# Multiplications of a constant in TensorE's waits, unrolled loops and evenly cut projection pieces in a kernel of two transformer blocks

## The diff under test

A new helper multiplies a constant tile into a PSUM bank that nobody reads. TensorE runs it ahead of waits and at ends of blocks in the short stages, and in the last batch of the second cross attention. The hardware loops become straight code. The keys' pieces are cut into 402, 400, 400 and 399 columns instead of 512, 512, 512 and 65, and the values' 13 chunks go in 8 pieces instead of 7, so a batch has 16 pieces in 16 half steps. The rows of a finished batch are folded one step later, the values of a batch's first pair come behind the piece beside them, and ScalarE's copies of the next context are halved and spread over four steps.

```diff
+def keep_busy(pe, m, bank, n):
+
+    half = m.ident[:, :].bitcast(BF16)
+    for _ in range(n):
+        pe.matmul(bank[:, 0:2 * P], half[:, 0:P], half, start=True, stop=True)
...
-def layer_norm(nc, m, tag, src, dst, dstT, affine=None, start=None):
+def layer_norm(nc, m, tag, src, dst, dstT, affine=None, start=None, busy=0):
...
                     pe.wait_ge(m.const_loaded, m.const_n)
+                    keep_busy(pe, m, idle, busy)
                     for t in range(TT):
                         pe.wait_ge(done, t + 1)
                         for c in range(KC):
                             pe.transpose(pT[:, c, P * t:P * t + P], dst[:, t, P * c:P * c + P],
                                          m.ident[:, :]).then_inc(turned, 1)
+                    keep_busy(pe, m, idle, 6 if busy else 0)
...
-        def bodies(eng, body):
-
-            body(0, True, False)
-            with eng.Fori(1, B // 2 - 1) as i:
-                body(i * 2, False, False)
-            body(B - 2, False, True)
+        def bodies(body):
+
+            for b in range(0, B, 2):
+                body(b, b == 0, b == B - 2)
...
+                keep_busy(pe, m, idle, 8)
...
+        idle = pD[:, 0, :]
...
+                keep_busy(pe, m, idle, 18)
...
+                keep_busy(pe, m, idle, 12)
...
+                    keep_busy(pe, m, pg, 12)
                     pe.wait_ge(kn_done, 1)
                     for c in range(KC):
                         for t in range(TT):
                             mm = pe.transpose(pkv[:, c, P * t:P * t + P], kn[:, t, P * c:P * c + P], m.ident[:, :])
                         mm.then_inc(kt_mm, 1)
+                    keep_busy(pe, m, pg, 6)
...
-        layer_norm(nc, m, "lng", o, kn, kT, (m.late["gl_lnw"][:, :], None, "gl"))
+        layer_norm(nc, m, "lng", o, kn, kT, (m.late["gl_lnw"][:, :], None, "gl"), busy=36)
...
+                    keep_busy(pe, m, idle, 38)
                     pe.wait_ge(xs_done, TT)
                     for c in range(KC):
                         for t in range(TT):
                             mm = pe.transpose(pT[:, c, P * t:P * t + P], xs[:, t, P * c:P * c + P], m.ident[:, :])
                         mm.then_inc(turned, 1)
+                    keep_busy(pe, m, idle, 8)
...
+                keep_busy(pe, m, pG[:, 0, :], 12)
...
-        VG = [range(2 * n, min(2 * n + 2, MC)) for n in range(-(-MC // 2))]
-
-        PIECES = [("k", n, j) for n in range(KC) for j in range(len(SEG))] + [("v", n, cs) for n, cs in enumerate(VG)]
+        KEYS = ((0, 402), (402, 400), (802, 400), (1202, M - 1202))
+        VG = [range(0, 2), range(2, 4), range(4, 6), range(6, 7), range(7, 9), range(9, 10), range(10, 12), range(12, MC)]
+
+        PIECES = [("k", n, j) for n in range(KC) for j in range(len(KEYS))] + [("v", n, cs) for n, cs in enumerate(VG)]
         NP = len(PIECES)
-        NKP = KC * len(SEG)
+        NKP = KC * len(KEYS)
...
-        def bodies(eng, body):
-
-
-            body(0, True, False)
-            with eng.Fori(1, B // 2 - 1) as i:
-                body(i * 2, False, False)
-            body(B - 2, False, True)
+            return i if t < T2 and i < NP else None
+
+        def bodies(body):
+
+            for b in range(0, B, 2):
+                body(b, b == 0, b == B - 2)
...
-                with sp.Fori(1, B - 2) as b:
+                for b in range(1, B - 2):
...
-                            piece(b + par + 1, 1 - par, i, pK[:, i % 2, :], 1)
-
-                    for t in range(T2 + 2 if last else T2):
+                        if i is not None and not (last and par > 0):
+                            piece(b + par + 1, (par + 1) % 2, i, pK[:, i % 2, :], 1)
+                        elif last and t >= PAIRS and (t, half) != (PAIRS, 0):
+                            pe.wait_ge(kv_lo, 1 + B * NP)
+                            keep_busy(pe, m, pK[:, half, :], 7)
+
+                    for t in range(T2 + 3 if last else T2):
                         now, before = t < T2, least + 1 <= t <= T2
                         if now:
                             for j in (1, 0):
                                 scores(t, j)
-                        if t - 2 >= least:
+                        if least <= t - 3 and (t - 3) % PAIRS == PAIRS - 1:
+                            fold_rows((t - 3) // PAIRS)
+                        valued = least <= t - 2 < T2
+                        first_pair = (t - 2) % PAIRS == 0
+                        if valued and not first_pair:
                             values(t - 2, 0)
                         if before:
                             turned_scores(t - 1, 0)
                         beside_piece(t, 0)
+                        if valued and first_pair:
+                            values(t - 2, 0)
                         if now:
                             for j in (2, 3):
                                 scores(t, j)
                         if before:
                             turned_scores(t - 1, 1)
-                        if t - 2 >= least:
+                        if valued:
                             values(t - 2, 1)
                         beside_piece(t, 1)
-                        if t - 2 >= least and (t - 2) % PAIRS == PAIRS - 1:
-                            fold_rows((t - 2) // PAIRS)
                         if now:
                             turn_maximum(t)
...
+                    def next_high(par, part, half):
+
+                        if half == 0:
+                            act.wait_ge(kv_mm, 1 + (b + par + 1) * NP)
+                            o, src = high_context(act, c0, b + par + 2, hl[par], part)
+                            act.activation(o[:, 0:HALF], src[:, 0:HALF], ACT.Copy)
+                        else:
+                            hi, src = ((hl[par].ah, c0.stA), (hl[par].bh, c0.stB))[part]
+                            act.activation(hi[:, HALF:M], src[:, HALF:M], ACT.Copy).then_inc(cast, 1)
...
+                        if not last and t % PAIRS in (2, 3, 4, 5):
+                            next_high(t // PAIRS, (t % PAIRS - 2) // 2, t % 2)
                         if before:
                             exponents(t - 1, 0)
                         beside_piece(t, 0)
                         if before:
                             exponents(t - 1, 1)
-                        if not last and t % PAIRS in (2, 3):
-                            par = t // PAIRS
-                            act.wait_ge(kv_mm, 1 + (b + par + 1) * NP)
-                            o, src = high_context(act, c0, b + par + 2, hl[par], t % PAIRS - 2)
-                            act.activation(o, src, ACT.Copy).then_inc(cast, 1)
...
+                    keep_busy(pe, m, idle, 24)
                         pe.wait_ge(x2_done, t + 1)
+                    keep_busy(pe, m, idle, 20)
...
+                    keep_busy(pe, m, idle, 24)
...
+                keep_busy(pe, m, idle, 36)
                 largest(0)
+                keep_busy(pe, m, idle, 8)
                 for t in range(TT):
                     pe.wait_ge(xq_done, t + 1)
                     for c in range(KC):
                         mm = pe.transpose(pT[:, c, tokens(t)], xq[:, t, P * c:P * c + P], m.ident[:, :])
                 mm.then_inc(turned, 1)
+                keep_busy(pe, m, idle, 16)
...
+                keep_busy(pe, m, idle, 12)
                 largest(1)
+                keep_busy(pe, m, idle, 30)
...
-                layer_norm(nc, m, "ln1", m.x, m.xn, m.xnT, start=lambda sp: load_middle(m, d, sp))
+                layer_norm(nc, m, "ln1", m.x, m.xn, m.xnT, start=lambda sp: load_middle(m, d, sp), busy=24)
-                layer_norm(nc, m, "ln2", m.x, m.xn, m.xnT)
+                layer_norm(nc, m, "ln2", m.x, m.xn, m.xnT, busy=24)
-            layer_norm(nc, m, "ln3", m.x, m.xn, m.xnT)
+            layer_norm(nc, m, "ln3", m.x, m.xn, m.xnT, busy=24)
```

More of the change, by code:

```diff
@@ L112, in layer_norm @@
         pT = ps(f"{tag}_pT", [P, KC, BANK])
+        idle = ps(f"{tag}_idle", [P, BANK])
         stats_done, mv_done, std_done, rstd_done, normed, scaled, done, turned, copied = (
@@ L399, in _ @@
                     load_slice0(sp, d, c0, 1, n)
-                bodies(sp, body)
+                bodies(body)
             @block.gpsimd
@@ L427, in _ @@
                     pool.memset(a[:, :, M0:MP], 0.0).then_inc(padded, 1)
-                bodies(pool, body)
+                bodies(body)
                 pool.wait_ge(m.w0_loaded, m.w0_n)
@@ L511, in body @@
                             turn_result(t - LAG - 1)
-                for b in range(0, B, 2):
-                    body(b, b == 0, b == B - 2)
+                bodies(body)
             @block.scalar
@@ L545, in body @@
                                 act.activation(o.rearrange("p o r -> p (o r)"), pV[:, n, :], ACT.Copy).then_inc(uhi_done, 1)
-                bodies(act, body)
+                bodies(body)
             @block.vector
@@ L590, in body @@
```

(39 more changed lines are left out.)

## The program it belongs to

```python
x = x + _L0_xattn_ref(_layernorm(x, axis=-1), ctx_768, ...)   # 16 heads of 64, softmax over 1601 keys
x = x + _L0_attn_ref(_layernorm(x, axis=-1), ...)             # gated linear attention, norm, projection
x = x + _L0_ffn_ref(_layernorm(x, axis=-1), ...)              # 8 experts, the best one for each token
x = x + _L1_xattn_ref(_layernorm(x, axis=-1), ctx_768, ...)   # 16 heads of 16, keys and values from ctx
x = x + _L1_attn_ref(_layernorm(x, axis=-1), ...)             # sigmoid of normalized q.k
x = x + _L1_ffn_ref(_layernorm(x, axis=-1), ...)              # quantized weights and activations, gelu
```

## Baseline

| what | before |
| --- | --- |
| median of 3 timed runs (lowest to highest) | 1126.77 us (1123.83 to 1128.06) |
| the profiled execution's own time | 1120.98 us |
| span of the profiled execution | 1119.2 us |
| TensorE matmul busy | 953.7 us (85%) |
| GpSimd busy | 639.1 us (57%) |
| VectorE busy | 647.2 us (58%) |

### Profiler output for the unedited kernel

One profiled execution on the slowest core, in us unless ns is written; L12 is line 12 of the kernel. 1 busy time (PEld: TensorE's weight loads), 2 busy tenths in 40 slices (PEclk: granted clock), 3 DMA queues, 4 the chain that ended last, 5 costly groups with the idle time before them and its releaser, 6 DMA issues. The chain is left out here.

```text
span 1119.2 us, 25004 instructions
## 1 busy us (share of the span) xinstructions
PE 953.7 (85%) x9476; PEld 659.4 (59%) x9476; DVE 647.2 (58%) x1401; ACT 585.2 (52%) x898; POOL 639.1 (57%) x363
## 2 busy tenths in 40 slices
PE   6789999999999999978866976988886988876766
PEld 2257777777777777755344544665664665654443
DVE  4634555554455554533574755777774776755675
ACT  4545555555555555532724344777574675532646
POOL 4157777777777877440124633987783886663000
PEclk9899999999999999988885988999997999966878
DMA  9189999999999996842201059434433432202000
GB/s 313 47 133 175 178 181 172 173 173 175 173 180 176 176 176 125 132 68 63 103 2 48 12 129 238 113 82 116 115 79 94 112 78 60 57 1 81 1 1 19
DMA packets 243695, 126.70 MB, mean 113 GB/s; under 512 B 223185, under 2 KB 224610, under 8 KB 242402
## 3 DMA queue, kind: packets, MB, share of 16 engines
q1 hardware_dynamic: 243586, 125.16, 53.4%
HBM read 48.81 MB, written 0.52 MB: 44 GB/s over the span
## 5 line engine op out<-in xcount | busy, mean ns | idle before, releaser
L415 POOL TENSOR_TENSOR pl<-prob,ph 128x1604 bf16<-128x1604 f32 x64 | 206.6, 3227 | 130.3 <-ACT ph L538 130.3
L1342 POOL TENSOR_TENSOR x_low<-x_prob 128x1024 bf16<-128x1024 f32 (+1 forms) x128 | 198.9, 1573 | 98.5 <-ACT x_prob L1535 94.0
L493 PE MATMUL pU<-ctx_nh,pth 128*128 128x192 bf16 (+1 forms) x832 | 205.6, 247 | 3.8 <-DMA ptl<-pl 3.7
L531 ACT ACTIVATE prob<-pS,nmax 128x1604 f32<-128x1604 f32 x64 | 102.3, 1598 | 201.0 <-DVE nmax L571 201.0
L493 PE MATMUL pU<-ctx_nh,ptl 128*128 128x192 bf16 (+1 forms) x832 | 205.4, 247 | 0.0
L493 PE MATMUL pU<-ctx_nl,pth 128*128 128x192 bf16 (+1 forms) x832 | 205.4, 247 | 0.0
L465 PE MATMUL pS<-ctx_ah,quA 128*128 128x400 bf16 (+1 forms) x512 | 152.0, 338 | 9.4 <-ACT prob L531 6.1
L564 DVE TENSOR_REDUCE mx<-pS 128x1 f32<-128x802 f32 x128 | 124.8, 992 | 21.9 <-PE pS L473 13.4
L581 DVE TENSOR_SCALAR u<-pU,rinv 128x192 f32<-128x192 f32 x64 | 26.7, 418 | 144.9 <-PE pV L501 142.9
L538 ACT ACTIVATE ph<-prob 128x1604 bf16<-128x1604 f32 x64 | 98.6, 1540 | 6.5 <-ACT prob L531 0.9
L1535 ACT ACTIVATE x_prob<-x_pE 128x1024 f32<-128x1024 f32 x64 | 65.5, 1023 | 61.1 <-PE x_pE L1432 60.8
(11 more groups left out here) (410 smaller groups left out, 2236.9 us busy)
## 6 DMA issues: line engine op xcount, KB each, us to landing
x_ks<-x_kh SPq DMA_DIRECT2D x128, 100.1 KB, 2.2
stN<-in_ctxn SPq DMA_DIRECT2D x24, 288.0 KB, 3.5
x_ks<-x_kl SPq DMA_DIRECT2D x64, 100.1 KB, 2.2
x_stA<-in_ctxT SPq DMA_DIRECT2D x8, 800.5 KB, 5.3
x_stB<-in_ctxT SPq DMA_DIRECT2D x16, 400.2 KB, 7.4
stA<-in_ctxT SPq DMA_DIRECT2D x8, 400.5 KB, 4.2
stA<-in_ctxT SPq DMA_DIRECT2D x8, 400.0 KB, 3.9
stN<-in_ctxn SPq DMA_DIRECT2D x8, 384.0 KB, 3.7
```

The source lines that it names most:

```text
L415: pool.tensor_tensor(pl[:, k, 0:M0], prob[:, k, :], ph[:, k, 0:M0], ALU.subtract).then_inc(lo_done, 1)
L493: mm = pe.matmul(pU[:, 0:DC], pr[0:w, k, n, :], cx[0:w, n, :], start=(n == 0 and a == 0), stop=(n == MC - 1 and a == 2))
L531: act.activation(prob[:, k, :].rearrange("p (n c) -> p n c", n=4), banks[:, :, 0:KW], ACT.Exp, bias=nmax[:, k:k + 1], scale=SCALE, accum_o ...
L1342: pool.tensor_tensor(low[:, k, chunks, :], prob[:, k, chunks, :], high_bits(k, chunks), ALU.subtract).then_inc(low_done, 1)
```

## Forecast, written ahead of the run

TensorE, in a chain of waits and often at low clock, bounds the short stages and last batch; engines share the attention loop's bound. 1126.8 - 11 - 4 - 8 - 14 + 3 = 1093 us, between 1076 and 1111.

## Timing with the edit

The edit saved 4.5% of the run time.

The changed kernel took 1076.37 us, the median of 4 runs (1075.99 to 1078.38); the kernel before took 1127.41 us beside it (1123.83 to 1131.80). The ratio is 0.955 (95% interval 0.951 to 0.959), a gain of 51 us. The forecast was 1093 us, a gain of 34 us; the time lies 0.4 us inside the lower end of the range.

The account below looks back on a forecast made before the run.

Parts of the forecast that it names:

- Hardware loop: Back edge of the second cross attention's loop: TensorE waits 4.2 and 4.5 us, restarts at low clock; straight code removes 11 us.
- The later fold of a finished batch's rows and the more even pieces of the projection: Second cross attention: each batch's fold waits 7.5 us in all; folding one step later, with more even pieces, gains 4 us.
- Short stages: Estimated 70 us of matmuls at the low level; high level gives back some 40%, half on the path: 14 us.
- overruns: Filler bursts mostly fit into the waits; where one overruns it delays the path, costing 3 us in all.
- Last batch of the second cross attention: Steps of 5.0 us should take about 4.0 at the high clock: 5 us gained, 8 us with the tail behind.
- The way to the other side: Clock stays low, bursts take 5 to 8 us, fifteen overruns outweigh loop's gain: 1140 us; slower by over 0.5%: 0.05.

## Afterwards

### Why the prediction was right in its direction and too small in its size

The main cause of the result, and by the traces the largest of four, is TensorE's clock in the short stages. With the fillers (multiplications of the constant) of the short stages left out, and all else of the change kept, the kernel took 1093.48 us; with them 1076.37 us, 17 of the 51 us. In the stretch from 525 to 605 us the granted clock went from 0.73 to 0.92, and the sixteen matmuls of one projection took 3.3 us instead of 5.6. The remaining 34 us are 10 to 12 us of straight code, 10 to 17 us of the new order of steps in the second cross attention, and 4 to 10 us of the fillers in its last batch; the medians of the four parts add up to 47 us, as the kernel before ran 3.6 us faster beside them. The forecast had 34 us in all. That the measured time still lies in its range, by 0.4 us, is the width of the range and not the sum: two terms were too small.

- **Hardware loop, 11 us forecast for its back edge: right.** Straight code alone made the kernel before 10.0 us faster (1123.81 to 1113.86 us), and the loops put back into the changed kernel cost 11.7 us (1088.09 us). It is the back edge: one step takes 13.6 us there, and 5.2 without it. As the forecast had it, the cost is TensorE's waits (4.6 and 2.1 us for nothing that the profile shows, while the other engines wait for TensorE or each other) and then work at the low level, 0.50 over 6 us.
- **The later fold of a finished batch's rows and the more even pieces of the projection, 4 us forecast: the term that was most mis-sized.** From the kernel before with straight code alone to the changed kernel without fillers the time fell by 16.7 us. The forecast counted only the fold's waits for VectorE, 7.5 us in all. In the traces, without the first step of the second cross attention, which took 6.0 to 10.1 us in different executions, the two kernels differ by 10 us. The old fold put back cost 6.1 us. Some 5 of these 10 us lay where the forecast didn't look: with straight code alone, three steps in the middle of the attention took 6.9, 8.0 and 6.9 us instead of 5.3, 6.4 and 5.3, at a mean clock of 0.75 to 0.79. The kernel before has two such steps (3.3 us); the windows of 28 us that hold them read 0.94 among others at 1.00, and were passed over. Which part of the new order took these low stretches away stays open: they are absent with the old pieces put back and with the old fold put back, and ScalarE's halved copies were not taken out alone. The even pieces, to which the forecast gave a share of the gain, bring nothing: the old ones put back took 1074.36 us.
- **Short stages, 14 us forecast less 3 us of overruns (bursts that end after their data has come): right mechanism, too small.** Measured net are 17 us. The forecast had 70 us of matmuls at the low level, of which the high level gives back 40%, half of it on the path. An estimate from windows of 2 us, each with its busy time and clock, bears out the 70 us: ahead of and behind the second cross attention it gives about 73 us in the kernel before, 70 us with only the last batch's fillers, and 11 us (without the fillers themselves) in the changed kernel. The 40% is what the projection's matmuls show (634 to 379 ns). So some 59 us moved to the high level, worth 24 us by the 40%, and with 1 us of overrun 18 us came out: about three quarters lie on the path and not half. That 1 us is the forget gate's first matmul, which starts so much later with the fillers than without, measured from the stage's start; other overruns may hide in the net gain.
- **Last batch of the second cross attention, 8 us forecast, 5 of them in the batch itself: borne out by the trace, not by the medians.** The last batch took 33.3 us before and 27.7 us after. With its fillers alone it took 27.7 us at a clock of 1.00, and without any filler 34.3 us at 0.50 and the batch ahead of it 1.1 us more. The medians of these two kernels differ by only 3.7 us (1097.16 and 1093.48 us), with runs of either spread over 3 to 6 us, so how much of the 8 us is real stays open.
- **The way to the other side (a clock that stays low, and bursts that are longer than the waits they fill, 1140 us) came about only in places.** By its own numbers, fifteen overruns of 2 to 3 us less the loop's 11 us, it would have come to 1146 to 1161 us. In the normalization ahead of the experts, 24 fillers took 2.8 us and ended 0.2 us ahead of the data that TensorE waited for. In the one ahead of the gated attention the same 24 took 4.4 us at a mean clock of 0.60, and the transposes behind them started 1.5 us later, from the first statistics, than without fillers. Most fillers ran at the high level: by tiles, nine of ten groups have a median of 272 or 273 ns, as in the burst of 2.8 us.

The Trainium skill describes, on its page TensorE: Matmul & The Clock Gate (section HAM oscillation — how this bites in real kernels), a kernel whose matmuls start at the low clock again after each wait for data. The traces here agree: without fillers the clock was 0.73 over 80 us of short stages whose matmuls are broken by waits of up to 5.9 us, and 0.92 with the waits filled.

### What to carry to other kernels

Where TensorE is one link of a serial chain, look at the granted clock of each stretch before the busy share: a matmul that multiplies a constant (here about 0.11 us for 256 columns at the high level) cost nothing where the burst ended before the data came, and the matmuls behind it ran at the high level. Size each burst by the low level too: the same 24 took 2.8 us in one place and 4.4 us in another, where the clock was low at first, and there they held up the chain. A single slow step in an even pattern is worth a closer window: windows of 28 us showed steps at 0.75 only as 0.94. A hardware loop that all engines run is not free: compare the spacing of steps across the back edge with that within the body before leaving it in.

### What the runs showed that was not expected

- The cost of the back edge, about 10 us for the batch (48.15 us instead of 37.82), was forecast, but its parts were not: of the 8.4 us that its step lost with the loops put back, TensorE's two waits of 4.6 and 2.1 us make 6.7, and the rest is work at the low level. The Trainium skill, on its page Advanced Engine Details and Errata (section Control Flow Timing), gives about 51 ns for a branch and 108 ns for a compare and branch. By that figure, an estimate, the branch itself would be lost in a step, so it does not explain the 10 us. What TensorE waits for at the edge is not in the records (the profile calls it "issue").
- The low clock struck inside the densest part of the second cross attention: with straight code alone three steps took 1.6 us more each, one of them at 0.54 in the 3.5 us where the clock was low, between windows at 1.00 and 0.96:

```profile
799.00:801.00 2.00, 0.93 (x11) 0.32 (x7) 1.47 (x6) 0.95 (x2) 2.00 (x3) 1.00 0.33 80
801.00:804.50 3.50, 3.44 (x29) 2.13 (x30) 0.81 (x1) 1.02 (x1) 1.86 (x2) 0.54 0.87 253
804.50:807.00 2.50, 2.50 (x26) 1.47 (x25) 1.75 (x6) 1.51 (x3) 2.00 (x2) 0.96 1.06 241
```

  In the first of them TensorE was busy for less than half of the time; then the clock fell. But that alone does not bring it: in three other batches of the same execution the same 2 us had the same 0.93 us of work, the clock stayed at 1.00 behind it, and the step took 5.3 us. What decides between them is not shown.
- The unrolled loops of the first cross attention brought nothing that shows above the scatter: the stage behind it began at 497.8 us before, and at 491.3 to 497.3 us in the seven executions of kernels that have them unrolled, 497.3 in the changed kernel. TensorE was unrolled in both kernels, and in both it was busy for 90% or more in nearly all slices of that stage.
